# A decoder kernel with its step orders laid out anew, and two ranking comparisons on GpSimd

### What does this kernel compute?

```python
# part 1: four layers; per layer
K, Q = elu(x@Wk+bk)+1, elu(x@Wq+bq)+1;  v = x@Wv+bv
V = Q * einsum('nsh,nsh->nh', K, v) / (Q * K.sum(1) + 1e-6)
x = ln(gelu(gelu(V@Wo+bo)) + x);  x = ln(gelu(gelu(x@W1+b1)@W2+b2) + x)
# part 2: cross attention with 16 heads over the 77 context keys
# part 3: routed block, per batch
scores = x @ w_router
_, idx = top_k(scores, 128)              # 128 of 1024 tokens
h = rmsnorm(x[idx], g1)                  # the chosen tokens alone:
x_attn = causal_attention(h) @ W_out.T   # 16 heads of 16
x_ff = silu(h2@W1.T) * (h2@W2.T) @ W3.T  # h2 = rmsnorm(x[idx] + x_attn, g2)
out = x with rows idx replaced by x[idx] + x_attn + x_ff
```

### Which lines change?

The four order lists and the bank table are laid out anew for the whole kernel; the steps themselves stay the same. The table of filler matmuls goes from 143 to 79: the 33 ahead of `f.pv:00` go, those ahead of `f.ao:00` fall from 29 to 7, `f.ms:11` loses 24, and `f.tp:11` and `f.var:00` get 7 and 12. In the new lists `f.pt:00`, `f.max:01` and `f.o:00` stand ahead of the second batch's comparisons on VectorE. The comparisons of blocks 6 and 7 of the second batch, three instructions, go to GpSimd, which counts them on a semaphore of their own, and VectorE keeps these blocks' tie marks.

```diff
 PE_ORDER (its part from the first batch's gather on)
-    f.oh:00 c.o:31 f.ga:00 f.tx:10 f.tx:11 f.ms:00 c.var1:30 f.sc:10 f.qk:00 f.v:00 f.mask:00 f.sc:11 f.s:00
-    f.col:10 f.mask:01 f.tx:12 f.tx:13 f.s:01 f.tp:00 f.rank:10 f.rank:11 f.pv:00 f.tp:01 f.rank:12 f.rank:13
-    f.rank:14 f.rank:15 f.pv:01 f.rank:16 f.rank:17 f.ao:00 f.oh:10 f.ms:01 f.ga:10 f.f1:00 f.ms:10 f.f2:00
...
+    f.rank:04 c.o:21 c.t:37 f.rank:05 f.rank:06 f.rank:07 c.den:31 f.oh:00 c.pv:31 f.ga:00 c.o:30 f.ms:00
+    c.var1:20 c.o:31 f.qk:00 f.mask:00 f.mask:01 f.v:00 c.var1:30 f.s:00 f.s:01 f.tx:10 f.tx:11 f.sc:10 f.tp:00
+    f.sc:11 f.pv:00 f.col:10 f.tp:01 f.tx:12 f.rank:10 f.tx:13 f.rank:11 f.rank:12 f.rank:13 f.rank:14 f.pv:01
+    f.rank:15 f.rank:16 f.rank:17 f.ao:00 f.oh:10 f.ms:01 f.ga:10 f.f1:00 f.ms:10 f.f2:00 f.f1:01 f.f2:01
...
 DVE_ORDER
-    f.cmp:06 f.cmp:07 c.cx:31 f.oht:00 c.r1:30 c.norm1:20 c.r1:31 f.h:00 c.norm1:30 f.kv:00 f.max:00 f.cmp:10
-    f.cmp:11 f.max:01 f.pt:00 f.cmp:12 f.cmp:13 f.cmp:14 f.cmp:15 f.pt:01 f.cmp:16 f.cmp:17 f.o:00 f.o:01
...
+    c.r1:21 f.oht:00 c.cx:31 c.r1:30 f.h:00 c.r1:31 c.norm1:20 f.kv:00 f.max:00 c.norm1:30 f.pt:00 f.max:01
+    f.o:00 f.cmp:10 f.cmp:11 f.cmp:12 f.cmp:13 f.cmp:14 f.pt:01 f.cmp:15 f.cmp:16 f.cmp:17 f.o:01 f.oht:10
...
 POOL_ORDER
-    c.ss1:30
+    c.ss1:30 f.cmp:16 f.cmp:17
...
-    pv:00*33 ao:00*29 ga:10*9 ms:11*24 f1:10*10 sct:10*15 var:02*23
+    ao:00*7 ga:10*9 tp:11*7 var:00*12 f1:10*6 sct:10*15 var:02*23
...
 VectorE, step "cmp"
-                    if lo < hi:
+                    if lo < hi and not (b and n >= ST - 2):
                         dve.tensor_scalar(ahead[b][:, n, lo:hi], Srow[b][:, lo:hi], at, None, op).then_inc(FS["cmp"], 1)
...
 GpSimd
+            if step == "cmp":
+                fafter(pool, "srow", b)
+                fafter(pool, "cmp", b, 1)
+                at = fmore[b]["scol"][:, n:n + 1]
+                for lo, hi, op in ((0, (n + 1) * P, ALU.is_lt), ((n + 1) * P, SEQ, ALU.is_le)):
+                    if lo < hi:
+                        pool.tensor_scalar(ahead[b][:, n, lo:hi], Srow[b][:, lo:hi], at, None, op).then_inc(FS["cmpg"], 1)
...
 TensorE, step "rank"
-                fafter(pe, "cmp", b, min(1 + 3 * (n + 1), 3 * ST))
+                if b and n >= ST - 2:
+                    fafter(pe, "cmpg", 0, n - ST + 4)
+                    fafter(pe, "cmp", b, 3 * ST - 4 + n - ST + 2)
+                else:
+                    fafter(pe, "cmp", b, min(1 + 3 * (n + 1), 3 * ST))
```

More of the change, by code:

```diff
@@ L79 @@
-    f.col:10 f.mask:01 f.tx:12 f.tx:13 f.s:01 f.tp:00 f.rank:10 f.rank:11 f.pv:00 f.tp:01 f.rank:12 f.rank:13
-    f.rank:14 f.rank:15 f.pv:01 f.rank:16 f.rank:17 f.ao:00 f.oh:10 f.ms:01 f.ga:10 f.f1:00 f.ms:10 f.f2:00
-    f.f1:01 f.f2:01 f.qk:10 f.v:10 f.mask:10 f.mask:11 f.s:10 f.s:11 f.dn:00 f.tp:10 f.sct:00 f.tp:11 f.pv:10
-    f.pv:11 f.sct:01 f.sct:02 f.sct:03 f.ao:10 f.ms:11 f.var:00 f.var:01 f.f1:10 f.f2:10 f.f1:11 f.f2:11 f.dn:10
-    f.sct:10 f.sct:11 f.sct:12 f.sct:13 f.var:02 f.var:03
+    K0:00 K1:00 K0:01 V0:00 Q0:00 Q1:00 V1:00 K1:01 Q0:01 Q1:01 V0:01 V1:01 K0:02 K1:02 V0:02 V1:02 K0:03 Q0:02
@@ new lines @@
+    Q1:02 K1:03 O0:00 O1:00 Q0:03 Q1:03 V0:03 V1:03 O0:01 mean1:00 O1:01 var1:00 O0:02 O1:02 O0:03 O1:03
+    mean1:01 U0:00 U1:00 U2:00 var1:01 U3:00 U4:00 D0:00 U5:00 U6:00 D1:00 mean1:02 U7:00 D2:00 mean1:03 D3:00
+    U0:01 U1:01 U2:01 mean2:00 U3:01 var1:02 U4:01 U5:01 U6:01 U7:01 var1:03 D0:01 var2:00 D1:01 U0:02 D2:01
+    U1:02 D3:01 U2:02 U3:02 U4:02 mean2:01 U5:02 D0:02 U6:02 D1:02 K0:10 K1:10 U7:02 D2:02 Q0:10 Q1:10 var2:01
+    D3:02 U0:03 U1:03 U2:03 V0:10 V1:10 mean2:02 K0:11 K1:11 V0:11 V1:11 var2:02 Q0:11 Q1:11 D0:03 U3:03 U4:03
@@ new lines @@
+    U5:03 O0:10 O1:10 U6:03 U7:03 D1:03 mean1:10 K0:12 K1:12 D2:03 var1:10 D3:03 Q0:12 V0:12 V1:12 O0:11 O1:11
+    U0:10 U1:10 U2:10 Q1:12 mean2:03 U3:10 D0:10 U4:10 U5:10 var2:03 mean1:11 D1:10 U6:10 U7:10 D2:10 var1:11
+    D3:10 Q0:13 K0:13 K1:13 V0:13 V1:13 mean2:10 Q1:13 U0:11 U1:11 U2:11 U3:11 U4:11 U5:11 U6:11 D0:11 var2:10
+    D1:11 O0:12 O1:12 O0:13 O1:13 U7:11 mean1:12 D2:11 V0:20 var1:12 mean1:13 V1:20 D3:11 K0:20 Q0:20 Q1:20
+    K1:20 U0:12 mean2:11 U1:12 U2:12 var1:13 U3:12 U4:12 U5:12 U6:12 U7:12 D0:12 var2:11 D1:12 U0:13 D2:12 U1:13
@@ new lines @@
+    U2:13 D3:12 U3:13 K0:21 K1:21 mean2:12 V0:21 V1:21 U4:13 Q0:21 Q1:21 D0:13 var2:12 D1:13 O0:20 O1:20 U5:13
+    U6:13 U7:13 O0:21 mean1:20 O1:21 K0:22 K1:22 D2:13 var1:20 D3:13 V0:22 V1:22 Q0:22 Q1:22 mean1:21 U0:20
+    U1:20 mean2:13 U2:20 U3:20 U4:20 U5:20 D0:20 var2:13 D1:20 U6:20 U7:20 D2:20 var1:21 D3:20 K0:23 K1:23 V0:23
+    Q0:23 mean2:20 V1:23 Q1:23 U0:21 U1:21 U2:21 U3:21 U4:21 U5:21 O0:22 O1:22 var2:20 D0:21 O0:23 O1:23 U6:21
+    D1:21 mean1:22 U7:21 D2:21 V0:30 mean1:23 var1:22 K0:30 D3:21 V1:30 K1:30 Q0:30 mean2:21 Q1:30 var1:23 U0:22
@@ new lines @@
+    U1:22 U2:22 var2:21 U3:22 U4:22 U5:22 D0:22 U6:22 U7:22 D1:22 K0:31 K1:31 D2:22 V0:31 D3:22 Q0:31 V1:31
+    Q1:31 mean2:22 U0:23 U1:23 U2:23 U3:23 O0:30 O1:30 var2:22 U4:23 O0:31 D0:23 mean1:30 U5:23 U6:23 O1:31
+    U7:23 D1:23 var1:30 D2:23 Q0:32 V0:32 Q1:32 D3:23 mean1:31 V1:32 K0:32 U0:30 U1:30 K1:32 U2:30 U3:30
+    mean2:23 U4:30 U5:30 U6:30 U7:30 var1:31 D0:30 var2:23 D1:30 c.kp:00 c.kp:01 c.bp:00 D2:30 U0:31 U1:31 U2:31
+    D3:30 V0:33 K0:33 K1:33 U3:31 mean2:30 U4:31 V1:33 D0:31 Q0:33 Q1:33 var2:30 O0:32 O1:32 D1:31 U5:31 U6:31
@@ new lines @@
+    U7:31 c.vp:00 mean1:32 c.vp:01 D2:31 O0:33 O1:33 c.vp:02 var1:32 c.vp:03 c.vp:04 D3:31 mean1:33 c.vp:10
+    c.vp:11 c.vp:12 c.vp:13 c.vp:14 U0:32 U1:32 var1:33 U2:32 mean2:31 U3:32 U4:32 U5:32 D0:32 U6:32 U7:32 D1:32
+    c.mean0:00 D2:32 var2:31 U0:33 U1:33 U2:33 D3:32 U3:33 c.var0:00 D0:33 c.mean0:10 mean2:32 U4:33 U5:33 U6:33
+    c.q:00 U7:33 c.var0:10 c.s:00 c.s:01 D1:33 c.fifth:00 c.s:02 c.s:03 D2:33 var2:32 c.t:00 c.q:01 D3:33 c.t:01
+    c.t:02 c.t:03 c.s:04 c.s:05 c.q:10 c.s:06 c.s:07 c.den:00 c.pv:00 c.fifth:01 c.t:04 c.q:11 c.mean0:20 c.t:05
@@ new lines @@
+    c.t:06 c.s:10 c.t:07 c.s:11 mean2:33 c.s:12 c.fifth:10 c.var0:20 c.pv:01 c.den:01 c.s:13 c.t:10 c.t:11
+    c.q:20 c.s:14 var2:33 c.s:15 c.o:00 c.t:12 c.fifth:11 c.t:13 c.t:14 c.o:01 c.pv:10 c.s:16 c.s:17 c.t:15
+    c.den:10 c.var1:00 c.q:21 c.s:20 c.mean0:30 c.t:16 c.t:17 c.s:21 c.s:22 c.pv:11 c.fifth:20 c.den:11 c.t:20
+    c.t:21 c.var0:30 f.tx:00 f.tx:01 c.t:22 c.s:23 c.s:24 c.o:10 c.s:25 c.t:23 c.o:11 c.fifth:21 c.pv:20 c.t:24
+    c.s:26 c.den:20 c.s:27 c.t:25 c.q:30 c.q:31 c.t:26 c.s:30 c.s:31 c.var1:10 c.t:27 f.sc:00 c.s:32 c.s:33
@@ new lines @@
+    c.fifth:30 c.t:30 c.den:21 f.tx:02 c.pv:21 c.t:31 c.t:32 c.s:34 c.s:35 c.s:36 f.sc:01 c.fifth:31 f.tx:03
+    c.t:33 f.col:00 c.t:34 c.pv:30 c.den:30 c.t:35 c.t:36 f.rank:00 f.rank:01 f.rank:02 c.s:37 c.o:20 f.rank:03
+    f.rank:04 c.o:21 c.t:37 f.rank:05 f.rank:06 f.rank:07 c.den:31 f.oh:00 c.pv:31 f.ga:00 c.o:30 f.ms:00
+    c.var1:20 c.o:31 f.qk:00 f.mask:00 f.mask:01 f.v:00 c.var1:30 f.s:00 f.s:01 f.tx:10 f.tx:11 f.sc:10 f.tp:00
+    f.sc:11 f.pv:00 f.col:10 f.tp:01 f.tx:12 f.rank:10 f.tx:13 f.rank:11 f.rank:12 f.rank:13 f.rank:14 f.pv:01
@@ L84 @@
+    f.rank:15 f.rank:16 f.rank:17 f.ao:00 f.oh:10 f.ms:01 f.ga:10 f.f1:00 f.ms:10 f.f2:00 f.f1:01 f.f2:01
+    f.qk:10 f.mask:10 f.mask:11 f.v:10 f.s:10 f.s:11 f.dn:00 f.tp:10 f.tp:11 f.pv:10 f.pv:11 f.sct:00 f.sct:01
+    f.ao:10 f.sct:02 f.sct:03 f.ms:11 f.var:00 f.var:01 f.f1:10 f.f2:10 f.f1:11 f.f2:11 f.dn:10 f.sct:10
+    f.sct:11 f.sct:12 f.sct:13 f.var:02 f.var:03
     """)
 ACT_ORDER = steps_of("""
-    wk:00 xh:00 wq:00 xh:01 wv:00 kexp:00 w1a:00 w1b:00 qexp:00 xh:02 kexp:01 qexp:01 w2:00 xh:03 vexp:00
@@ L87 @@
[L87 to L106, removed]
@@ L107 @@
-    c.pt:14 c.fifth:10 c.q:21 c.exp:15 c.dinv:10 c.exp:16 c.pt:15 c.exp:17 c.sq0:30 c.sq1:00 c.pt:16 c.pt:17
-    c.fifth:11 c.exp:20 c.rstd0:30 c.rstd1:00 c.dinv:11 c.exp:21 c.pt:20 c.exp:22 c.q:30 c.pt:21 c.exp:23 c.q:31
-    c.pt:22 c.exp:24 c.pt:23 c.fifth:20 f.xn:00 f.xn:01 c.exp:25 c.exp:26 c.pt:24 c.pt:25 c.sq1:10 c.dinv:20
-    c.exp:27 f.srow:00 c.pt:26 c.pt:27 c.fifth:21 c.exp:30 c.rstd1:10 c.dinv:21 c.pt:30 c.exp:31 c.exp:32
-    c.pt:31 c.pt:32 c.exp:33 f.srow:01 c.pt:33 c.fifth:30 c.exp:34 c.dinv:30 c.pt:34 f.xn:02 f.xn:03 c.exp:35
@@ L112 @@
-    c.exp:36 c.pt:35 c.pt:36 c.exp:37 c.pt:37 c.fifth:31 c.dinv:31 c.sq1:20 c.rstd1:20 f.oh:00 c.sq1:30 f.xs:00
-    f.rstd:00 c.rstd1:30 f.q:00 f.xn:10 f.xn:11 f.srow:10 f.srow:11 f.exp:00 f.xn:12 f.xn:13 f.pt:00 f.exp:01
-    f.pt:01 f.x1sq:00 f.oh:10 f.rstd:01 f.xs:10 f.silu:00 f.rstd:10 f.silu:01 f.q:10 f.exp:10 f.exp:11 f.pt:10
-    f.pt:11 f.square:00 f.square:01 f.x1sq:10 f.rstd:11 f.zguess:00 f.zguess:01 f.silu:10 f.silu:11 f.square:02
+    wk:00 xh:00 wv:00 wq:00 xh:01 kexp:00 w1a:00 w1b:00 qexp:00 xh:02 kexp:01 qexp:01 w2:00 xh:03 kexp:02
@@ new lines @@
+    vexp:00 vexp:01 qexp:02 kexp:03 wk:10 go:00 qexp:03 wv:10 vexp:02 sq1:00 vexp:03 rstd1:00 go:01 x1h:00 go:02
```

(58 more changed lines are left out.)

46 lines of the change are left out of this document (37 added, 9 removed).

### What does the profiler show before the change?

The page is one execution under the profiler, slowest core; times in us unless marked ns, Lnnn a source line. Parts: engine busy times, 40 slices in busy tenths (PEclk is TensorE's granted clock), DMA queues, the critical chain, the costliest instruction groups (busy, mean ns, idle before and its releaser), DMA issues.

```text
span 850.1 us, 11034 instructions
## 1 busy us (share of the span) xinstructions
PE 829.2 (98%) x3863; PEld 578.7 (68%) x3863; DVE 701.1 (82%) x1045; ACT 627.7 (74%) x819; POOL 19.9 (2%) x37
## 2 busy tenths in 40 slices
...
GB/s 244 93 1 49 1 1 2 0 50 51 0 1 49 2 0 50 15 35 14 7 0 1 1 149 0 40 11 2 0 38 79 2 34 1 1 1 2 1 32 69
DMA packets 10364, 23.98 MB, mean 28 GB/s; under 512 B 1182, under 2 KB 2120, under 8 KB 9544
## 3 DMA queue, kind: packets, MB, share of 16 engines
...
## 4 chain that ended last, share of the span: by engine, by line
PE 90%; DVE 5%; ACT 3%; issue 1%; ACTq 0%; DVEq 0%
PE bank L1257 19%; PE bank L1258 19%; PE bank L1259 18%; PE bank L1281 6%; PE bank L1388 4%; PE bank L1355 3%; PE bank L1285 3%; PE bank L1288 3%; PE bank L1364 2%; PE bank L1375 2%; PE bank L1326 1%; PE bank L1521 1%; PE bank L1439 1%; PE bank L1505 1%; PE bank L1403 1%; PE bank L1347 1%
## 5 line engine op out<-in xcount | busy, mean ns | idle before, releaser
L806 ACT ACT_TABLE_LOAD x88 | 112.9, 1283 | 1.6
L1257 PE MATMUL bank<-hl,W2h 128*128 128x512 f32 x256 | 110.5, 432 | 0.0
L1257 PE MATMUL bank<-x1l,W1h 128*128 128x512 f32 x256 | 109.9, 429 | 0.2
L655 ACT ACTIVATE HF<-bank,allvec 128x512 f32<-128x512 f32 x128 | 82.9, 686 | 36.5 <-PE bank L1259 33.1
L1258 PE MATMUL bank<-hh,W2l 128*128 128x512 f32 x256 | 100.5, 393 | 0.0
L1258 PE MATMUL bank<-x1h,W1l 128*128 128x512 f32 x256 | 100.4, 392 | 0.0
L1259 PE MATMUL bank<-x1h,W1h 128*128 128x512 f32 x256 | 100.3, 392 | 0.0
L1259 PE MATMUL bank<-hh,W2h 128*128 128x512 f32 x256 | 100.2, 392 | 0.0
L1257 PE MATMUL bank<-xl,WAh 128*128 128x512 f32 x192 | 82.1, 428 | 1.7 <-DVE xl L837 1.7
L947 DVE TENSOR_TENSOR hl<-HF,hh 128x1024 fp32r<-128x1024 f32 x64 | 80.3, 1255 | 2.2
L1258 PE MATMUL bank<-xh,WAl 128*128 128x512 f32 x192 | 76.1, 396 | 0.0
...
## 6 DMA issues: line engine op xcount, KB each, us to landing
...
```

The costliest lines, as they stand in the source:

```text
L655: act.activation(HF[:, j % 2, f % 2], slot(f"U{f}", L, t), ACT.Gelu_apprx_tanh, bias=col(L, "b1", f)).then_inc(S["h"], 1)
L806: act.preload_act_table_set(need)
L1257: pe.matmul(out, wh, l, start=start, stop=False)
```

### How fast was the old version?

| | before |
|---|---|
| median of 3 runs | 851.78 us (850.87 to 852.17) |
| profiled execution: its time, its span | 852.06 us, 850.1 us |
| TensorE (PE) busy | 829.2 us, 98% of the span |
| VectorE (DVE) busy | 701.1 us, 82% |
| ScalarE (ACT) busy | 627.7 us, 74% |
| GpSimd (POOL) busy | 19.9 us, 2% |
| chain that ended last, by engine | PE 90%, DVE 5%, ACT 3% |

### What was expected?

It took VectorE's unbroken work up to the second batch's one-hot matrix, then an unchanged 65 us serial chain, to set the end. Comparisons moved (1.6 us) plus order (2.0 us) gave 3.6 us, 851.8 to 848.2 us; range 843.5 to 853.5 us.

### Did it help?

The edit hardly moved the run time (+0.26%).

| | before | changed |
|---|---|---|
| median of 19 runs each | 851.01 us (850.32 to 852.58) | 853.88 us (852.38 to 854.48) |
| ratio to before, 95% interval | | 1.0026 (1.002 to 1.0033) |
| span of the profiled execution | 850.1 us | 850.7 us |
| GpSimd busy | 19.9 us | 28.8 us |
| from the copy of the second batch's scores to its one-hot matrix | 14.54 us | 13.53 us |

The changed kernel is 0.26% slower by the ratio, 2.2 us (the medians differ by 2.9 us). Single executions differ by short falls of TensorE's clock (here 720 to 730 us before, 50 to 75 us after), so spans are compared by stages and whole kernels by the ratio.

The account below looks back on a forecast made before the run.

Parts of the forecast that it names:

- The comparisons of blocks 6 and 7 leave VectorE, 1.6 us gained, all of it on the path: Second batch's ranking: moving two blocks' comparisons off VectorE takes 0.87 + 0.74 = 1.6 us off the path.
- The order is worth 2.0 us: Before the one-hot matrix: a cross attention output step fills VectorE's 5.07 us norm wait, replacing fillers; 2 us counted.
- GpSimd ends first, in 5.1 us: Second batch's ranking: GpSimd's 2048 elements take an estimated 5.1 us, VectorE's remaining work about 7.7 us.
- The strongest way to a slower kernel, 853.7 us: GpSimd's two blocks take 13.2 us, one-hot matrix 3.9 us later, less 2 us of the order: 853.7 us.
- Taking fillers away is free: Before the one-hot matrix: 3.8 us of useless TensorE matmuls; the new list needs none there before the output projection's seven.

### Why was the prediction wrong?

It forecast 848.2 us, 3.6 us faster; the kernel became 2.2 us slower (ratio 1.0026).

**The main cause.** While GpSimd compares two blocks, VectorE's own comparisons take nearly twice as long. In the changed kernel the comparisons of four blocks took 1.64, 1.64, 1.73 and 1.55 us instead of about 0.87 us each, 3.05 us more in all, for 1.6 us of work taken off VectorE. With the two blocks put back on VectorE and the new order kept, the kernel took 849.01 us, 0.21% less than the kernel before; with GpSimd's share it is 0.26% more. So GpSimd's help costs 0.47%, 4.0 us. With all comparisons on VectorE and GpSimd repeating two blocks into a buffer that nothing reads, the loss was 0.43%: it is the neighbour, not its result or a wait for it.

The Trainium skill, "Perfetto Trace Analysis", section "Optimizing Scalar/DVE Operations", says that GpSimd's only SBUF port is VectorE's second pair, which an operation using both ports holds exclusively, so that moving work between the two might not help. The trace agrees that it did not help (0.87 to 1.64 us for a block's comparisons). It does not show VectorE holding GpSimd off: GpSimd's comparison of 1024 elements took 2.85 us beside VectorE's comparisons, and 2.85 us too in the old order, beside VectorE's softmax steps from PSUM. So for these comparisons the price fell on VectorE, as far as the two rows show.

**Point by point.** "The step" below is the way from VectorE's copy of the second batch's scores to the start of its one-hot matrix.

- *The comparisons of blocks 6 and 7 leave VectorE, 1.6 us gained, all of it on the path.* This is the step of the prediction that failed. The work left, but what GpSimd does to VectorE meanwhile was put at nothing: in the new order the term was not -1.6 but +4.0 us. With the comparisons moved in the old order it was +1.1 us (ratio 1.0013, 1.0002 to 1.0023).
- *The order is worth 2.0 us.* The size held: the order and its fillers, without GpSimd's share, gave 0.21%, 1.8 us. That is luck, for the way was another. The prediction wanted to use a wait of 5.07 us for the first batch's norm and to save fillers. In the new order VectorE still waits 4.71 and 0.78 us on the way to that norm, and those fillers, 3.8 us, had stood on no path, as VectorE worked without a pause from 767.7 us up to the one-hot matrix. What the traces show is that the first batch's one-hot matrix starts earlier, at 740.84 instead of 748.19 us (a short fall of the clock in the trace before is part of this), and that from there to the second batch's takes longer, 40.5 instead of 36.4 us. Within that, three of the first batch's attention steps moved ahead of the second batch's comparisons, so that the step shrinks from 14.54 to 10.38 us while the scores come later. What else in the order makes up the 1.8 us stays open.
- *GpSimd ends first, in 5.1 us.* It took 6.4 us and did end first; no engine waited for it. The reasoning asked when GpSimd would be done, and not what it does to VectorE meanwhile.
- *The strongest way to a slower kernel, 853.7 us.* The time came near by luck, the mechanism was another: it had GpSimd too late, at 13.2 us. Counted from the copy of the scores in the trace before (770.07 us) these end at 783.3 us, ahead of the one-hot matrix at 784.61, so the 3.9 us of delay that it named do not follow from the rows. A contention showed in the prediction's own rows, as GpSimd's addition took 1.65 us beside a busy VectorE and 1.27 us beside an idle one; the price on the other side was not asked for.
- *Taking fillers away is free.* In the new order without GpSimd's share it is: the clock stayed full from 780 to 800 us. Beside the slowed VectorE it is not: TensorE worked 1.98 of 5 us while it waited for comparisons, then ran at 1.2 GHz for 3 us. Fillers in these waits, written to a free PSUM bank, kept it at 2.4 GHz and brought the step from 13.53 to 12.37 us and the kernel to a ratio of 1.0005 to the one before.

**Where the 4.0 us lie.** The step takes 10.38 us in the new order without GpSimd's share and 13.53 with it, 3.15 us more. VectorE's own work grew by 1.6 us (3.05 of stretch, less 1.46 for the blocks moved, counted from start to start). Then it waited for TensorE, 0.95 us for a product of the first batch's softmax and 0.42 us for the ranks; without GpSimd's share it waited for neither. With fillers that kept the clock full the first wait was gone and the second was 0.31 us; that is most of the 1.2 us that came through the clock. So the work moved away bought almost nothing once the clock had fallen: when VectorE kept all eight blocks and GpSimd repeated two for nobody, the step took 13.68 us, only 0.15 more. The rest of the 4.0 us between the two profiled executions (850.7 and 846.7 us) is 0.3 us behind the one-hot matrix and 0.55 us ahead of the scores, where the changed kernel's trace has a short fall of the clock (granted 0.93 from 50 to 75 us) and the other has none.
